# Summing the scan's states by accumulating transfers instead of GpSimd additions in a Mamba, attention and FFN layer

**Profiler page.** The page is one execution under the profiler, slowest core; times in us unless marked ns, Lnnn a source line. Parts: engine busy times, 40 slices in busy tenths (PEclk is TensorE's granted clock), DMA queues, the critical chain, the costliest instruction groups (busy, mean ns, idle before and its releaser), DMA issues. The chain is left out here.

```text
span 1521.8 us, 18744 instructions
## 1 busy us (share of the span) xinstructions
PE 1247.1 (82%) x4962; PEld 608.2 (40%) x4962; DVE 1205.9 (79%) x1614; ACT 898.0 (59%) x1966; POOL 1042.8 (69%) x788
## 2 busy tenths in 40 slices
PE   5676888989898988989888988898899888658785
PEld 1232253445334543444334533453345435433243
DVE  4488679878987899769978887888888885537898
ACT  4355447666666566546666566656665674646565
POOL 3599979877887788767977787778877780000154
PEclk9788899999989998999999999999999999987999
DMA  5300400021001300130013001200031003000011
GB/s 161 125 1 0 145 2 4 9 91 77 7 8 50 116 6 6 50 118 8 8 50 118 8 8 50 104 8 7 16 138 63 8 9 113 28 11 14 1 42 70
DMA packets 49589, 70.64 MB, mean 46 GB/s; under 512 B 12624, under 2 KB 40144, under 8 KB 45392
## 3 DMA queue, kind: packets, MB, share of 16 engines
q1 hardware_dynamic: 49488, 69.46, 13.3%
HBM read 56.58 MB, written 8.65 MB: 43 GB/s over the span
## 5 line engine op out<-in xcount | busy, mean ns | idle before, releaser
L636 POOL TENSOR_TENSOR u<-v,Bb 128x512 f32<-128x512 f32 x512 | 674.2, 1329 | 212.4 <-DVE he L1035 186.8
L1035 DVE TENSOR_TENSOR_SCAN he<-bank,u 128x512 f32<-128x512 f32 x512 | 608.5, 1208 | 46.9 <-ACT bank L783 30.9
L783 ACT ACTIVATE bank<-dt,A 128x508 f32<-128x508 f32 x512 | 351.6, 690 | 160.4 <-DVE he L1035 155.6
L1337 PE MATMUL bank<-he,identf 128*128 128x512 f32 x512 | 270.5, 655 | 3.3 <-DVE he L1035 3.3
L1332 PE MATMUL bank<-he,identf 128*128 128x512 f32 x256 | 152.6, 680 | 118.5 <-POOL he L640 105.1
L799 ACT ACTIVATE Pr<-bank,nmax 128x128 f32<-128x128 f32 x512 | 145.3, 367 | 99.4 <-DVE nmax L1081 99.4
L640 POOL TENSOR_TENSOR he<-he 128x512 f32<-128x512 f32 x128 | 180.9, 1414 | 0.5 <-DVE he L1035 0.5
L1337 PEld LDWEIGHTS bank<-he,identf 128*128 128x128 f32 x512 | 104.7, 209 | 133.6 <-issue 113.3
L1081 DVE TENSOR_REDUCE nmax<-bank 128x4 f32<-128x512 f32 x128 | 86.5, 676 | 61.8 <-PE bank L1361 61.8
L1360 PE MATMUL bank<-KB,x1T 128*128 128x512 f32 x256 | 134.3, 607 | 0.1
L1323 PE MATMUL bank<-xg,w_dt 128*128 128x512 f32 x256 | 119.7, 611 | 9.2 <-DVE Va L1022 7.9
(11 more groups left out here) (153 smaller groups left out, 1802.4 us busy)
## 6 DMA issues: line engine op xcount, KB each, us to landing
Bb<-b_rows SPq DMA_DIRECT2D x32, 1024.0 KB, 7.2
KB<-kT SPq DMA_DIRECT2D x512, 8.0 KB, 1.8
xT<-in_xT SPq DMA_DIRECT2D x8, 512.0 KB, 9.9
ctxT<-in_ctxT SPq DMA_DIRECT2D x8, 512.0 KB, 3.9
xres<-in_x SPq DMA_DIRECT2D x8, 512.0 KB, 6.1
x_rows<-x SPq DMA_DIRECT2D x32, 128.0 KB, 1.9
Bb<-x_rows SPq DMA_DIRECT2D x8, 512.0 KB, 7.6
xg<-in_w SPq DMA_DIRECT2D x2, 1024.0 KB, 6.8
```

Of the source, the lines that this page charges most:

```text
L636: nc.gpsimd.tensor_tensor(u[:, n % 4, :], v[:, c % 2, :], Bb[:, n, :], ALU.mult).then_inc(u_done, 1)
L783: nc.scalar.activation(dA[n % 2][:, :].rearrange("p (b l) -> p b l", b=B)[:, :, 1:], dt[:, c % 2, :].rearrange("p (b l) -> p b l", b=B)[:, ...
L1035: nc.vector.tensor_tensor_scan(he[:, n % 8, :], dA[n % 2][:, :], u[:, n % 4, :], 0.0, ALU.mult, ALU.add)\
L1337: mm(ysum[:, :], identf[:, :], he[:, n % 8, :], start=n == 0, stop=n == NS - 1).then_inc(sum_done, 1)
```

**Starting point.**

| | before |
|---|---|
| device time, median of 3 runs | 1517.26 us (1514.56 to 1524.19) |
| the profiled execution's own time | 1523.62 us |
| its span | 1521.8 us |
| TensorE (PE) busy | 1247.1 us, 82% |
| VectorE (DVE) busy | 1205.9 us, 79% |
| GpSimd (POOL) busy | 1042.8 us, 69% |
| ScalarE (ACT) busy | 898.0 us, 59% |
| mean granted TensorE clock | 0.938 of full speed |
| moved by DMA | 70.64 MB |

**Computes.**

```python
x_ssm, res = split(x @ W_in.T); x_ssm = silu(conv(x_ssm) + b_conv)       # 512 channels
B = (x_ssm @ W_x.T)[:, :, 16:]                                           # 16 states
dt = softplus(x_ssm @ W_dt.T + b_dt);  A = -exp(A_log)
def step(h, inp):
    h = exp(dt_t[:, :, None] * A) * h + dt_t[:, :, None] * B_t[:, None, :] * x_t[:, :, None]
    y_t = h.sum(-1) + D * x_t
x1 = layernorm(x + (y * silu(res)) @ W_out.T)
x2 = layernorm(x1 + cross_attention(x1, ctx))      # causal, 16 heads of 16
out = layernorm(x2 + ffn(x2))                      # activations to uint8, weights to int8
```

**Change tried.**

- The four pair additions of GpSimd in a chunk are gone. After each group of four scans GpSimd issues one transfer from SBUF to SBUF that adds the last two of the group's states onto the first two. TensorE then adds only those two: eight products a chunk.
- The ring `he` has 12 places, three groups of four, in an order with two exceptions a tile at which a group's place was last used two groups before.
- D*x is added by TensorE, as a product of x with a diagonal matrix built once, and VectorE's addition is gone. The gate stands in slot 6 of the next chunk, before in slot 2.
- B is projected and stored per sequence (four products of 128 columns for one of 512, four stores for one).
- The key blocks of the attention have 64 rows for 128, so the tensor is half as large.
- Two of the out-projection's pieces and their residuals stand in other slots.

```diff
-        he = sb("he", [P, 8, TOK])
-        y1 = e2
+        he = sb("he", [P, 3, 4, TOK])
+        diagD = sb("diagD", [P, C, P])
...
-        KB = sb("KB", [P, 2, KM, HP, L])
+        KB = sb("KB", [P, 2, KM, HG, L])
...
+        FOLD = 4
+        GROUPS = NS // FOLD
+        SUMS = NS // 2
+        GATE_AT = 6
+        PLACES = (0, 1, 2) * 5 + (1,)
+        REUSED = (4, 2, 4) + (3,) * 12 + (2,)
...
-        PAIRED = (0, 2, 4, 6)
-        SUMS = NS - len(PAIRED)
...
-        WOUT, RES1 = (3, 5, 7, 13), (4, 6, 8, 14)
+        WOUT, RES1 = (5, 6, 7, 13), (6, 7, 8, 14)
...
-                sp.dma_start(b_rows_d[bass.ds(f.t, 1), :, :].rearrange("a n t -> (a n) t"), b_sb[:, :])\
-                    .then_inc(b_stored, 16)
+                for b in range(B):
+                    sp.dma_start(b_rows_d[bass.ds(f.t, 1), :, b * L:b * L + L].rearrange("a n t -> (a n) t"),
+                                 b_sb[CT * b:CT * b + NS, :]).then_inc(b_stored, 16)
...
-            def add_pair(t, c, k):
-                pool.wait_ge(scan_done, NS * (C * t.t + c) + 2 * k + 2)
-                nc.gpsimd.tensor_tensor(he[:, 2 * k % 8, :], he[:, 2 * k % 8, :], he[:, (2 * k + 1) % 8, :], ALU.add)\
-                    .then_inc(pair_done, 1)
+            def fold(t, c, j, driven):
+                if not driven:
+                    pool.wait_ge(scan_done, FOLD * groups_before(t, c, j + 1))
+                group = he[:, place(c, j), :, :]
+                nc.gpsimd.dma_start(group[:, 0:2, :], group[:, 2:4, :], accum_op=ALU.add).then_inc(folded[j], 16)
...
-                    if n and n % 2 == 0 and n // 2 - 1 in PAIRED:
-                        add_pair(t, c, n // 2 - 1)
+                    if n and n % FOLD == 0:
+                        fold(t, c, n // FOLD - 1, at)
+                    if n == 0 and (c or has_prev):
+                        fold(*chunk_before(t, c), GROUPS - 1, at)
...
             def scan(t, c, n, has_prev):
                 s = NS * (C * t.t + c) + n
-                if n >= 8:
-                    dve.wait_ge(sum_done, sums_before(t, c, n - 7))
-                elif has_prev or c:
-                    dve.wait_ge(sum_done, sums_before(*chunk_before(t, c), n + 9))
+                j = n // FOLD
+                before = REUSED[GROUPS * c + j]
+                if has_prev or GROUPS * c + j >= before:
+                    dve.wait_ge(sum_done, 2 * groups_before(t, c, j - before + 1))
...
-                nc.vector.scalar_tensor_tensor(y1[:, :], xg[:, t.slot, c, 0, :], Dc[:, c:c + 1], ysum[:, :],
-                                               ALU.mult, ALU.add).then_inc(y1_done, 1)
-                dve.wait_ge(y1_done, j + 1)
-                nc.vector.tensor_tensor(xg[:, t.slot, c, 1, :], y1[:, :], xg[:, t.slot, c, 1, :], ALU.mult)\
+                nc.vector.tensor_tensor(xg[:, t.slot, c, 1, :], ysum[:, :], xg[:, t.slot, c, 1, :], ALU.mult)\
                     .then_inc(y_done, 1)
...
-                    if n == 2 and (c or has_prev):
+                    if n == GATE_AT and (c or has_prev):
                         gate(*chunk_before(t, c))
...
-                    ins = mm(fb[0:NS, :], w_xb[:, k, :], xg[:, f.slot, k, 0, :], start=k == 0, stop=k == C - 1)
+                    for b in range(B):
+                        ins = mm(fb[CT * b:CT * b + NS, 0:L], w_xb[:, k, :], xg[:, f.slot, k, 0, b * L:b * L + L],
+                                 start=k == 0, stop=k == C - 1)
...
+            def add_folded(t, c, j, has_prev):
+                if j == 0:
+                    if has_prev or c:
+                        pe.wait_ge(y_done, C * t.t + c)
+                    mm(ysum[:, :], diagD[:, c, :], xg[:, t.slot, c, 0, :], start=True, stop=False)
+                pe.wait_ge(folded[j], 16 * (C * t.t + c + 1))
+                for k in range(2):
+                    mm(ysum[:, :], identf[:, :], he[:, place(c, j), k, :], start=False,
+                       stop=j == GROUPS - 1 and k == 1).then_inc(sum_done, 1)
...
-                mm(sbank[:, :], qT[:, m, :], KB[:, b % 2, m, HG * half:HG * half + HG, :], start=True, stop=False)
+                mm(sbank[:, :], qT[at:at + HG * DH, m, :], KB[at:at + HG * DH, b % 2, m, :, :], start=True, stop=False)
...
-                    if n == 0 and (c or has_prev):
-                        add_states(*chunk_before(t, c), NP - 1, True)
-                    if n >= 4 and n % 4 == 0:
-                        add_states(t, c, n // 2 - 1, has_prev)
-                    if n % 4 == 3:
-                        add_states(t, c, n // 2 - 1, has_prev)
+                    if n % FOLD == 0 and n >= 2 * FOLD:
+                        add_folded(t, c, n // FOLD - 2, has_prev)
+                    elif n % FOLD == 0 and (c or has_prev):
+                        add_folded(*chunk_before(t, c), GROUPS - 2 + n // FOLD, True)
```

More of the change, by code:

```diff
@@ L38, in decoder_layer @@
     BG = 4
-    N_CONSTS_V = 8
-    NP = NS // 2
+    N_CONSTS_V = 9
     LN_EPS = 1e-5
@@ L91, in decoder_layer @@
         v = sb("v", [P, 2, TOK])
-        b_sb = sb("b_sb", [NS, TOK])
+        b_sb = sb("b_sb", [P, L])
         Bb = sb("Bb", [P, NS, TOK])
@@ L137, in decoder_layer @@
         xq = dt[:, :, :].rearrange("p a b -> p (a b)").bitcast(bf16).rearrange("p (s n) -> p s n", s=2)
-        hr = he[:, 0:4, :]
+        hr = he[:, 0, :, :]
         hj = xg_flat[:, 4096:8192].rearrange("p (f n) -> p f n", f=FC)
@@ L229, in decoder_layer @@
         scan_done = sem("scan_done")
+        folded = [sem(f"folded{j}") for j in range(4)]
         sum_done = sem("sum_done")
-        pair_done = sem("pair_done")
-        y1_done = sem("y1_done")
         y_done = sem("y_done")
@@ L361, in decoder_layer, with place, groups_before @@
         SLOTS = C * NS
+        FOLD = 4
[4 more added lines that the diff above has]
+        REUSED = (4, 2, 4) + (3,) * 12 + (2,)
+        def place(c, j):
+            return PLACES[GROUPS * c + j]
+        def groups_before(t, c, j):
+            return GROUPS * (C * t.t + c) + j
         LEAD = 3
         DECAY_LEAD = 1
-        PAIRED = (0, 2, 4, 6)
-        SUMS = NS - len(PAIRED)
[L369 to L376, removed]
         FRONT_AT = (7, 16, 25, 34)
@@ L489, in store_b @@
                 sp.wait_ge(b_copied, f.t + 1)
-                sp.dma_start(b_rows_d[bass.ds(f.t, 1), :, :].rearrange("a n t -> (a n) t"), b_sb[:, :])\
-                    .then_inc(b_stored, 16)
+                for b in range(B):
+                    sp.dma_start(b_rows_d[bass.ds(f.t, 1), :, b * L:b * L + L].rearrange("a n t -> (a n) t"),
+                                 b_sb[CT * b:CT * b + NS, :]).then_inc(b_stored, 16)
             def spread_b(f, g, first):
                 if g == 0:
-                    sp.wait_ge(b_stored, 16 * (f.t + 1))
+                    sp.wait_ge(b_stored, 16 * B * (f.t + 1))
                 if not first:
@@ L510, in key_blocks @@
                     for h in range(HP):
-                        sp.dma_start(KB[DH * h:DH * h + DH, b % 2, m, h, :],
+                        sp.dma_start(KB[DH * h:DH * h + DH, b % 2, m, h % HG, :],
                                      kT[DH * h:DH * h + DH, m, b * L:b * L + L]).then_inc(kb_in[b % 2], 16)
@@ L676, in _ @@
             main_loop(pool, step)
+            fold(LAST, C - 1, GROUPS - 1, None)
             for p in range(LAST_SLOTS):
@@ L753, in b_copy @@
                 act.wait_ge(bp_full, f.t + 1)
-                act.wait_ge(b_stored, 16 * f.t)
-                nc.scalar.copy(b_sb[:, :], fb[0:NS, :]).then_inc(b_copied, 1)
+                act.wait_ge(b_stored, 16 * B * f.t)
+                nc.scalar.copy(b_sb[:, :], fb[:, 0:L]).then_inc(b_copied, 1)
             def dt_stage(t, c, piece, has_prev):
@@ L761, in dt_stage @@
                     act.wait_ge(dt_done, j)
-                    if c or has_prev:
-                        act.wait_ge(y_done, j - 1)
                     nc.scalar.activation(e2[:, :], fb[:, :], ACT.Exp, bias=bdt[:, c:c + 1]).then_inc(dt_exp, 1)
@@ L1028, in scan @@
                 s = NS * (C * t.t + c) + n
-                if n >= 8:
-                    dve.wait_ge(sum_done, sums_before(t, c, n - 7))
-                elif has_prev or c:
-                    dve.wait_ge(sum_done, sums_before(*chunk_before(t, c), n + 9))
+                j = n // FOLD
+                before = REUSED[GROUPS * c + j]
+                if has_prev or GROUPS * c + j >= before:
+                    dve.wait_ge(sum_done, 2 * groups_before(t, c, j - before + 1))
                 dve.wait_ge(dA_done, s + 1)
                 dve.wait_ge(u_done, s + 1)
-                nc.vector.tensor_tensor_scan(he[:, n % 8, :], dA[n % 2][:, :], u[:, n % 4, :], 0.0, ALU.mult, ALU.add)\
+                nc.vector.tensor_tensor_scan(he[:, place(c, j), n % FOLD, :], dA[n % 2][:, :], u[:, n % 4, :], 0.0, ALU.mult, ALU.add)\
                     .then_inc(scan_done, 1)
@@ L1132, in _ @@
```

(12 more changed lines are left out.)

**Estimate beforehand.** No engine was full in the main loop (VectorE busy 772, TensorE 802 of 920 us), with VectorE mostly waiting for TensorE. Gains of 23, 52 and 10 us less about 24 us net 61: 1517 becomes 1456 us, range 1405 to 1525.

**Effect.** Slower: a run takes 3.0% more time than it did.

| | before | after |
|---|---|---|
| device time, median of 4 runs | 1520.72 us (1514.56 to 1526.6) | 1567.2 us (1565.58 to 1567.8) |
| ratio | | 1.0304, 95% interval 1.0257 to 1.0352 |
| span of the profiled execution | 1521.8 us | 1563.5 us |
| mean granted TensorE clock | 0.938 | 0.882 |
| moved by DMA | 70.64 MB | 137.73 MB |

The account below looks back on a forecast made before the run.

Parts of the forecast that it names:

- the sum: Over the main loop's 32 chunks, gains of 23, 52 and 10 us less about 24 us: net 61 us faster.
- term for the ring: Two places a tile reused after two groups, not three, leave no slack: 1 to 2 us each, about 24 us lost.
- VectorE's D step: In the main loop, removing this VectorE work gives 23 us over 32 chunks.
- TensorE's waits: In the main loop, half of TensorE's 78 us waiting for GpSimd and VectorE reaches VectorE: 52 us over 32 chunks.
- lighter work: In the main loop, shorter TensorE work (about 2 us a chunk) and less GpSimd traffic beside VectorE may add 10 us.
- 5 to 8 us forecast from the plain ones: Per four scans, a 512 KB accumulating transfer lands within some 5 to 8 us, mostly hidden by TensorE reading 9.6 us later.
- The strongest way to slower: Issues hold GpSimd some 4 us, making it the limit: 10.4 us per four scans, 1617 us; slower by over 1%: 0.16.

**Why the prediction was wrong.**

The forecast was 1456 us, 61 us faster; the change measured 1567.2 us beside 1520.7, slower by 3.0%. Of the 107 us between the two, about 40 are a cost that the sum left out, about 8 a term for the ring that was too small, and about 54 a gain that was forecast too large.

**What made the kernel slower is the cost that the sum left out: the attention's score products on 64 rows instead of 128.** The smaller key blocks, put alone into the kernel before, took it from 1519.9 to 1560.3 us. The changed kernel with its score products on all 128 rows took 1526.7 us instead of 1567.2 (it then sums the scores of two heads, so it only serves to time the same amount of work). So they cost about 40 us from either side. The sum has no term for the smaller key blocks, and no reason is given for leaving them out: TensorE's work was counted by the number of products. But each 64-row product is followed by one on 128 rows, which adds the causal mask, and the load of the mask's weights waited for the end of the 64-row product: 104.2 us of waiting in 128 loads with the blocks alone, 31.5 us before.

With the blocks alone half of the cost is in the loop (the scans from first to last start took 1220 us instead of 1200), where the granted clock was 0.96 of 2.4 GHz as before; there a lower clock was not the cause. The other half is in the attention of the last tile, which has no scans beside it (149.5 us instead of 126), and there the clock fell from 0.86 to 0.69, between its two levels of 1.2 and 2.4 GHz. A mask product started 1.05 us behind its score product instead of 0.86; an estimate from these two is 24 us in 128 groups, and 4 us for the 20 groups of that last stage, so that most of its 24 us would go with the lower clock. No run parted the late loads from the clock.

**The term for the ring was in the right place and too small.** The ring holds the scanned states, in three groups of four places. Two places a tile where a group was reused after two groups were priced at 1 to 2 us each, 24 us in all. One of the two, at the fifth scan of a tile, cost about 5 us in most tiles, the other next to nothing; the scans' wait for TensorE's sums was 40.4 us. With the ring's places taken in turn (and the loop over the middle tiles written out), that wait was 3.2 us and the time fell by 31.5 us, from 1564.6 to 1533.0. The step that failed was to price the wait by the slack of the transfer; in the timeline the sum that frees the place stands in TensorE's fixed order behind a projection of 3.7 us, transposes and scores.

**The gain itself was well under half of what was forecast.** Without the 64-row products (again for timing alone) and with the even ring the kernel took 1490.6 us beside 1522.1, a gain of 31.5 us, where the sum had 85 before it subtracted the ring (23 for VectorE's D step, 52 for TensorE's waits, 10 for lighter work). That this gain and the cost of the uneven ring are both 31.5 us is chance; it is why the change without the 64-row products came out at no gain. The traffic of the transfers has a price that the sum did not have: with a quarter of the bytes the changed kernel took 1548.9 us, 18 us less. Where the rest of the 54 us went is read from the rows and was not tried; the projection of B per sequence and the moved slots had no run of their own. Two terms look too large:

- VectorE's busy time was to fall by 23 us and more; it fell from 1205.9 to 1193.0. The D step (23.2 us) went, the gate's product went from 34.4 to 21.2 us and the first norm's last step from 32.0 to 14.7, but the convolution steps rose from 82.1 to 103.7, their first step from 33.0 to 40.2 and the clipping of the step sizes from 23.9 to 30.0. It is not the traffic, since with a quarter of the transferred bytes the convolution steps still took 101.0 us. The timeline shows where the rise is: most of these steps still take about 0.75 us, but some that run beside two of GpSimd's multiplications in a row take up to 2.87 us, and end only after the second of them; before, the longest took 1.40 us. Two steps of the changed kernel:

```profile
419.30 2.76 POOL L636 TENSOR_TENSOR u<-v,Bb 128x512 f32<-128x512 f32 x2
419.75 2.87 DVE L1002 SCALAR_TENSOR_TENSOR zz<-pad,cw,zz 128x512 f32<-128x512 f32 x1
...
423.68 0.72 DVE L1002 SCALAR_TENSOR_TENSOR zz<-pad,cw,zz 128x512 f32<-128x512 f32 x1
```

So the new order of GpSimd's work beside VectorE is the likely cause; no run tried it.

- TensorE's waits ahead of its sums fell, from 77.8 to 29.2 us in the stretch, and half of them were to reach VectorE. But other waits of TensorE grew, of the next tile's projections for VectorE and GpSimd, from 1.2 to 26.8 and from 15.0 to 39.8 us over the whole execution, so less was left to reach it; that is a reading of the waits, which no run tried. These groups before:

```profile
L1289 PE MATMUL bank<-xT,w_in 128*128 128x512 f32 x128 | 66.6, 646 | 11.8 <-DMA cb<-in_b_conv 7.7 <-ACT zz L740 1.5 <-DVE dt L1016 1.2
L1318 PE MATMUL bank<-xg,w_xb 128*16 128x512 f32 x64 | 30.8, 626 | 15.0 <-POOL xg L620 15.0
```

and after:

```profile
L1293 PE MATMUL bank<-xT,w_in 128*128 128x512 f32 x128 | 83.5, 788 | 36.6 <-DVE dt L1019 26.8 <-DMA cb<-in_b_conv 7.6 <-ACT zz L745 1.5
L1323 PE MATMUL bank<-xg,w_xb 128*16 128x128 f32 x256 | 15.3, 416 | 39.8 <-POOL xg L620 39.8
```

A smaller slip lies in the term for lighter work: three products fewer a chunk were taken as 2 us. In the rows a product is two passes of 0.68 us (190 passes for 95 products before), so they are 4 us a chunk; how much of that reached the time is not shown.

**What was right.** An accumulating transfer of 512 KB lands in 4.7 us, just under the 5 to 8 us forecast from the plain ones, and is mostly hidden: TensorE waited 25.0 us for these transfers in the 920 us of the loop. The strongest way to slower that was named, an issue that holds GpSimd for some 4 us, did not happen; no row before gave that figure, and an issue holds it for 0.91 us. GpSimd did not become the limit: in the same stretch it waited 227.9 us for the scans. That the change is slower, as this rival had it, came of another cause.

**What to carry to other kernels.**

Price every part of a diff, also the one that only makes room: here the blocks cut to 64 rows to save memory cost 40 us, more than the rest of the change could gain. Where a buffer's reuse has an irregular place, look up what the freeing engine has to do first in its fixed order, not how soon the data could be ready. A stage at the end that shows the same products in more time is a clean place to find a cause, since the scans and their transfers are over there.

**What the runs showed of the hardware.**

- A product on 64 rows was no shorter than one on 128 (two passes 1.12 us against 1.02), and a 128-row weight load behind it started only at its end (at 1323.05 us, product from 1322.00 for 1.12 us). Behind a 128-row product the load starts during it (at 1310.90 us, product from 1310.47 for 1.02 us). The Trainium skill, "TensorE: Matmul & The Clock Gate", Part 3 on packing small matmuls, says in its list of what overlaps that a weight load overlaps running products only where the row group differs; the same part also lets a load go ahead where it targets the background weight buffer. The trace differs from the list: behind a product on the same 128 rows the load did overlap, and behind a product on half of its rows it did not. Which buffer a load went to, no run here shows.
- The attention of the last tile had a granted clock of 0.69 to 0.71 in the kernels with 64-row products and of 0.85 to 0.89 in those without, with much the same waits of TensorE for ScalarE ahead of the transposes there (23.8 us before, 20.9 after). In the loop it was otherwise: 0.96 before and with the 64-row blocks alone, 0.91 in the changed kernel with 128-row products. What lowered it there was not tried.
- A convolution step of VectorE beside two GpSimd multiplications in a row took 2.87 us, where most take about 0.75 us, and ended after the second of them. That GpSimd held it up is a reading of the timeline and was not tried.
- An accumulating transfer from SBUF to SBUF of 512 KB landed 4.7 us after its issue at the median; a plain spread of 1024 KB went from 7.6 to 8.7 us beside it.
